# Output projection of two attention layers by three fp16 products, its operands halved by GpSimd

**Profile.** The page is one execution under the profiler, slowest core; times in us unless marked ns, Lnnn a source line. Parts: engine busy times, 40 slices in busy tenths (PEclk is TensorE's granted clock), DMA queues, the critical chain, the costliest instruction groups (busy, mean ns, idle before and its releaser), DMA issues.

```text
span 372.6 us, 9306 instructions; the slowest of 8 cores (362.1 to 372.6 us)
## 1 busy us (share of the span) xinstructions
PE 317.4 (85%) x3310; PEld 255.6 (69%) x3310; DVE 300.5 (81%) x933; ACT 242.1 (65%) x636; POOL 146.9 (39%) x208
## 2 busy tenths in 40 slices
PE   2479979697879999978978799999888977999893
PEld 1156646343858999968867489999767864888682
DVE  0286999978689999997385889999984677999964
ACT  3246554334379999997214699999985034799950
POOL 3182449146653222100165645555200347465201
PEclk9857999899999999999999699999999987899999
DMA  4749991000704544473000032532621000000000
GB/s 127 220 109 299 329 328 58 0 5 3 258 14 157 172 162 157 127 234 106 4 0 0 6 81 75 168 105 73 182 76 58 0 2 1 17 16 7 19 2 28
DMA packets 18846, 35.24 MB, mean 95 GB/s; under 512 B 3920, under 2 KB 10576, under 8 KB 17776
## 3 DMA queue, kind: packets, MB, share of 16 engines
q1 hardware_dynamic: 18224, 29.39, 26.6%
q10 hardware_dynamic: 576, 5.24, 3.9%
HBM read 31.99 MB, written 0.34 MB: 87 GB/s over the span
## 4 chain that ended last, share of the span: by engine, by line
PE 31%; DVE 28%; ACT 16%; issue 10%; POOL 6%; DMA 6%; SPq 1%; DVEq 0%; POOLq 0%; ACTq 0%
ACT over L1273 7%; PE bank L812 6%; PE bank L978 5%; ACT over L1283 4%; DVE over L1766 4%; DMA over<-in_experts_dram 3%; DVE over L1776 3%; PE bank L966 3%; PE bank L967 3%; DMA qB<-qT 3%; PE bank L839 2%; PE bank L733 2%; DVE x L1511 2%; DVE over L1403 2%; POOL rstd L543 1%
## 5 line engine op out<-in xcount | busy, mean ns | idle before, releaser
L1273 ACT ACTIVATE over<-over,nmax 128x512 f32<-128x512 f32 (+3 forms) x160 | 91.3, 574 | 4.1 <-DVE nmax L1766 4.1
L1766 DVE CUSTOM_DVE_ANT_0 over<-bank,bias_space,sn 128x512 f32<-128x512 f32 (+3 forms) x160 | 86.4, 555 | 5.6 <-PE bank L967 4.5
L1776 DVE SCALAR_TENSOR_TENSOR over<-bank,over 128x512 f16<-128x512 f32 (+1 forms) x128 | 73.6, 582 | 11.0 <-ACT over L1283 10.6
L1283 ACT ACTIVATE over<-bank 128x512 f16<-128x512 f32 (+1 forms) x128 | 65.6, 519 | 13.4 <-PE bank L978 12.5
L978 PE MATMUL bank<-ident,over 128*128 128x128 f32 x416 | 66.8, 279 | 7.0 <-DVE over L1776 5.6
L978 PEld LDWEIGHTS bank<-ident,over 128*128 128x128 f32 x416 | 48.0, 143 | 16.8 <-ACT over L1273 8.5
L966 PE MATMUL bank<-kh,qT 128*128 128x512 f16 (+3 forms) x160 | 49.3, 318 | 4.2 <-DMA qB<-qT 2.0
L967 PE MATMUL bank<-kl,qB 65*128 65x512 f16 (+3 forms) x160 | 49.6, 318 | 0.0
L647 POOL TENSOR_TENSOR qs<-qn,qs 128x512 f16<-128x512 f32 (+1 forms) x21 | 20.9, 996 | 56.8 <-DVE qs L1708 56.8
L997 PE MATMUL bank<-vh,over 128*128 128x64 f16 x416 | 41.4, 193 | 0.5 <-DVE over L1776 0.5
L999 PE MATMUL bank<-vh,over 128*128 128x64 f16 x416 | 41.4, 193 | 0.0
(11 more groups left out here) (175 smaller groups left out, 734.8 us busy)
## 6 DMA issues: line engine op xcount, KB each, us to landing
bias_space<-bias_rows SPq DMA_DIRECT2D x16, 512.0 KB, 4.5
bias_space<-in_bias_dram SPq DMA_DIRECT2D x4, 1280.0 KB, 14.5
bias_space<-in_bias_dram ACTq DMA_DIRECT2D x4, 1280.0 KB, 6.6
over<-in_experts_dram SPq DMA_DIRECT2D x10, 384.0 KB, 7.1
over<-in_L_cond_Wq_dram SPq DMA_DIRECT2D x2, 1024.0 KB, 7.7
over<-in_L_cond_Wout_dram SPq DMA_DIRECT2D x2, 1024.0 KB, 8.3
qB<-qT SPq DMA_DIRECT2D x14, 128.0 KB, 2.8
wq<-in_L_cond_Wq_dram SPq DMA_DIRECT2D x1, 1024.0 KB, 9.5
```

The costliest lines, as they stand in the source:

```text
L1273: nc.scalar.activation(w, w, ACT.Exp, bias=nmax[it.n % 2][:, t, h:h + 1], scale=-1.0, accum_out=rsum[it.n % 2][:, t, h:h + 1]).then_inc(ex ...
L1283: nc.scalar.activation(prh[h][:, at:at + n], psT[number % 2][:, 0:n], ACT.Copy, scale=PROB_SCALE).then_inc(prT_high, 1)
L1766: vec.tensor_tensor_reduce(pr[h][:, offs[t]:offs[t] + n], psS[number % 3][:, 0:n], bt, negd, sn[it.n % 2][:, t, h:h + 1], ALU.add, ALU.min ...
L1776: vec.scalar_tensor_tensor(prl[h][:, at:at + n], psT[number % 2][:, 0:n], PROB_SCALE, prh[h][:, at:at + n], ALU.mult, ALU.subtract).then_i ...
```

**Timings so far.**

| quantity | value |
|---|---|
| time, median of 3 runs | 374.76 us (371.92 to 379.08) |
| the profiled execution's own time | 374.36 us |
| its span, slowest core | 372.6 us |
| busy: PE, DVE, ACT, POOL | 317.4, 300.5, 242.1, 146.9 us |
| layer 0, pairs, from 107 to 167 us: ACT, PE, DVE, POOL busy of 60 | 59.59, 56.96, 55.48, 14.14 us |
| layer 0, tail, from 167 to 188 us: PE, DVE, ACT, POOL busy of 21 | 19.36, 13.38, 10.23, 1.66 us |
| layer 1, pairs, from 213 to 273 us: ACT, DVE, PE, POOL busy of 60 | 57.88, 57.66, 56.37, 29.29 us |
| layer 1, tail, from 275 to 296 us: PE, DVE, ACT, POOL busy of 21 | 19.57, 12.58, 9.18, 1.80 us |

**Reference program.**

```python
xn = layernorm(x, g_in)
q = (xn @ Wq).reshape(b, n, H, DH).transpose(0, 2, 1, 3)
k, v = split(xn @ Wkv)                      # null key and value put ahead
sim = einsum('bhid,bjd->bhij', q, k) + bias # causal and padding mask
attn = softmax(sim, axis=-1)
out = einsum('bhij,bjd->bhid', attn, v)
out = out.transpose(0, 2, 1, 3).reshape(b, n, H * DH)
x = x + layernorm(out @ Wo, g_out)          # Wo: 1024 x 256
```

**Change tried.** In layers 0 and 1, pairs 0 to 6 of the projection are now three fp16 products each: high half of the heads by high half of the weights, high by low, low by high. Pair 7 and layer 2 stay fp32. GpSimd makes the halves: per pair a cast and a subtraction for the heads (128 x 512), and, during the pairs of layer 0, for both layers' weights, a scaling by 64, a cast and a subtraction for each pair (128 x 256). The heads are held at 16 times their value; the norm that follows takes its epsilon accordingly. outT is cut to two alternating slots and one for pair 7 (layer 2 keeps one for each pair), so ScalarE's copy waits for the halving two pairs back.

```diff
--- before.py
+++ after.py
@@ -50,6 +50,8 @@
 VALUE_SCALE = 16.0
 WEIGHT_SCALE = 64.0
 NORM_SCALE = 32.0
+
+OUT_SCALE = 16.0
 N_BIAS = 4
 N_WLOAD, N_W16 = 5, 6
 
@@ -211,7 +213,10 @@
         brow_own = first.take(ROW, H)
 
         after = Space()
-        outT = after.take(PAIRS * S).rearrange("p (k n) -> p k n", k=PAIRS)
+
+        outT_space = after.take(4 * S)
+        outT_slots = outT_space.rearrange("p (k n) -> p k n", k=4)
+        outT_own = outT_space.rearrange("p (k n) -> p k n", k=PAIRS)
         pr = [after.take(CAUSAL) for _ in range(2)]
         prh = [after.take(CAUSAL // 2).bitcast(F16) for _ in range(2)]
         prl = [after.take(CAUSAL // 2).bitcast(F16) for _ in range(2)]
@@ -220,6 +225,8 @@
             wq.append(after.take(KC * H * DH).rearrange("p (k n) -> p k n", k=KC))
             wkv.append(after.take(KC * 2 * DH).rearrange("p (k n) -> p k n", k=KC))
             wo.append(after.take(PAIRS * D).rearrange("p (k n) -> p k n", k=PAIRS))
+        wo16 = [after.take((PAIRS - 1) * D).bitcast(F16).rearrange("p (k c n) -> p k c n", k=PAIRS - 1, c=2) for _ in range(2)]
+        o16 = after.take((PAIRS - 1) * S).bitcast(F16).rearrange("p (k c n) -> p k c n", k=PAIRS - 1, c=2)
 
         bank = [ctx.enter_context(nc.psum_tensor(f"bank{n}", [P, 512], F32)) for n in range(8)]
         psS, psT, psO, psQ, psX = bank[0:3], bank[3:5], bank[5], bank[6], bank[7]
@@ -310,6 +317,10 @@
         o_ready = sem("o_ready")
         oT_done = sem("oT_done")
         oT_copied = sem("oT_copied")
+        oT_high = sem("oT_high")
+        oT_halved = sem("oT_halved")
+        wo_step = sem("wo_step")
+        wo_halved = sem("wo_halved")
 
         expert_loaded = [sem(f"expert_loaded{n}") for n in range(NE)]
         bias_loaded = [sem(f"bias_loaded{n}") for n in range(N_BIAS)]
@@ -385,6 +396,11 @@
 
             tiles = ap.rearrange("p (t n) -> p t n", n=P)
             return tiles if layer == 0 else tiles[:, :, ::-1]
+
+        def outT(layer, k):
+            if layer == 2:
+                return outT_own[:, k]
+            return outT_slots[:, 3 if k == PAIRS - 1 else k % 2]
 
         def out_tiles(layer, t=0):
 
@@ -531,11 +547,13 @@
             nc.gpsimd.tensor_copy(ident16[:], ident[:]).then_inc(consts_ready, 1)
             steps = [10]
 
-            def rsqrt(number, src, tmp, dst, mult=None, least=None):
+            wo_steps = [0]
+
+            def rsqrt(number, src, tmp, dst, mult=None, least=None, eps=LN_EPS):
 
                 pool.wait_ge(rsq_in, number + 1)
                 if mult is None:
-                    nc.gpsimd.tensor_scalar(tmp, src, LN_EPS, None, ALU.add).then_inc(pool_step, 1)
+                    nc.gpsimd.tensor_scalar(tmp, src, eps, None, ALU.add).then_inc(pool_step, 1)
                 else:
                     nc.gpsimd.tensor_scalar(tmp, src, mult, least, ALU.mult, ALU.max).then_inc(pool_step, 1)
                 steps[0] += 1
@@ -592,7 +610,10 @@
 
             def between(n):
                 for kind, layer, t in RSQ:
-                    if (kind == "out" and layer == n - 1) or (kind == "ln" and layer == n):
+                    if kind == "out" and layer == n - 1:
+                        held = OUT_SCALE * (WEIGHT_SCALE if layer < 2 else 1.0)
+                        rsqrt(rsq(kind, layer, t), mv[:, t, 1:2], rtmp[:, t:t + 1], rstd[:, t:t + 1], eps=LN_EPS * held ** 2)
+                    elif kind == "ln" and layer == n:
                         rsqrt(rsq(kind, layer, t), mv[:, t, 1:2], rtmp[:, t:t + 1], rstd[:, t:t + 1])
                     elif kind == "nk" and layer == n:
                         rsqrt(rsq(kind, layer), nss[:, 0:1], nss[:, 1:2], nss[:, 2:3], 1.0, 1e-24)
@@ -651,15 +672,46 @@
                     if it and it.n >= 2:
                         bias_mask(it.n)
 
+                def halve_heads(it):
+
+                    if not it or it.n == PAIRS - 1:
+                        return
+                    pool.wait_ge(oT_copied, it.count(1, 1))
+                    number = (PAIRS - 1) * layer + it.n + 1
+                    nc.gpsimd.tensor_copy(o16[:, it.n, 0], outT(layer, it.n)).then_inc(oT_high, 1)
+                    pool.wait_ge(oT_high, number)
+                    nc.gpsimd.tensor_tensor(o16[:, it.n, 1], outT(layer, it.n), o16[:, it.n, 0], ALU.subtract).then_inc(oT_halved, 1)
+
+                def halve_out_weights(which, k):
+                    pool.wait_ge(out_weights_loaded[which], 32)
+                    w = wo[which][:, k, :]
+                    nc.gpsimd.tensor_scalar(w, w, WEIGHT_SCALE, None, ALU.mult).then_inc(wo_step, 1)
+                    wo_steps[0] += 1
+                    pool.wait_ge(wo_step, wo_steps[0])
+                    if k == PAIRS - 1:
+                        return
+                    nc.gpsimd.tensor_copy(wo16[which][:, k, 0], w).then_inc(wo_step, 1)
+                    wo_steps[0] += 1
+                    pool.wait_ge(wo_step, wo_steps[0])
+                    nc.gpsimd.tensor_tensor(wo16[which][:, k, 1], w, wo16[which][:, k, 0], ALU.subtract).then_inc(wo_halved, 1)
+
                 def raw_body(before2, before, it, after, after2):
                     q_low_half(after)
                     next_bias(after2)
+                    if it:
+                        for which in range(2):
+
+                            halve_out_weights(which, (it.n + PAIRS - 1) % PAIRS)
+                    if before2:
+                        halve_heads(before2.ahead(-1))
 
                 def body(before2, before, it, after, after2):
                     q_rsqrt_norm(before2)
                     q_norm(before2)
                     q_low_half(before2)
                     q_squares(before)
+                    if before2:
+                        halve_heads(before2.ahead(-3))
 
                 def short_body(before2, before, it, after, after2):
                     q_squares(before2)
@@ -668,6 +720,9 @@
                     q_low_half(before2)
 
                 positions(layer, (raw_body, body, short_body)[layer])
+                if layer == 1:
+                    halve_heads(Item(1, 5))
+                    halve_heads(Item(1, 6))
             between(3)
 
         @block.tensor
@@ -807,10 +862,18 @@
                     if t == 1:
 
                         pe.wait_ge(masked, tiles_before(layer + 1))
+                tile = slice(t * P, (t + 1) * P)
                 for k in range(summed[layer][t], upto):
-                    pe.wait_ge(oT_copied, PAIRS * layer + k + 1)
-                    ins = pe.matmul(y_rows(t), outT[:, k, t * P:(t + 1) * P], wo[layer][:, k, :],
-                                    start=(k == 0), stop=(k == PAIRS - 1))
+                    if layer == 2 or k == PAIRS - 1:
+                        pe.wait_ge(oT_copied, PAIRS * layer + k + 1)
+                        ins = pe.matmul(y_rows(t), outT(layer, k)[:, tile], wo[layer][:, k, :],
+                                        start=(k == 0), stop=(k == PAIRS - 1))
+                        continue
+                    pe.wait_ge(oT_halved, (PAIRS - 1) * layer + k + 1)
+                    pe.wait_ge(wo_halved, 2 * (PAIRS - 1))
+                    for half, (o_half, w_half) in enumerate(((0, 0), (0, 1), (1, 0))):
+                        ins = pe.matmul(y_rows(t), o16[:, k, o_half, tile], wo16[layer][:, k, w_half, :],
+                                        start=(k == 0 and half == 0), stop=False)
                 if upto == PAIRS:
                     ins.then_inc(proj_done, 1)
                 summed[layer][t] = upto
@@ -1296,9 +1359,12 @@
                     if not it:
                         return
                     act.wait_ge(oT_done, it.count(1, 1))
-                    nc.scalar.activation(outT[:, it.n, 0:tiles * P].rearrange("p (t n) -> p t n", n=P),
+                    if layer < 2 and it.n < PAIRS - 1:
+
+                        await_(act, oT_halved, (PAIRS - 1) * layer + it.n - 1)
+                    nc.scalar.activation(outT(layer, it.n)[:, 0:tiles * P].rearrange("p (t n) -> p t n", n=P),
                                          turned(layer, psX[:, 0:tiles * P]), ACT.Identity,
-                                         bias=nvT[:], scale=1 / (PROB_SCALE * VALUE_SCALE)).then_inc(oT_copied, 1)
+                                         bias=nvT[:], scale=OUT_SCALE / (PROB_SCALE * VALUE_SCALE)).then_inc(oT_copied, 1)
 
                 def bulk_loads(it):
 
@@ -1454,6 +1520,7 @@
                 step(vec.tensor_copy(maskv[:], mask8[:]))
                 link(vec.tensor_tensor(kscale[:, 1:3, :], kscale[:, 1:3, :], qscale[:], ALU.mult))
                 step(vec.tensor_scalar(maskv[:], maskv[:], 1.0, MASK, ALU.subtract, ALU.mult))
+                step(vec.tensor_scalar(nvT[:], nvT[:], OUT_SCALE, None, ALU.mult))
                 link(vec.tensor_scalar(kscale[:, 1:3, :], kscale[:, 1:3, :], NORM_SCALE, None, ALU.mult))
 
             def hidden(e):
```

**Outcome.** Change in run time: +7.1%.

The changed kernel takes 399.84 us (median of 4, 399.16 to 400.89) where the kernel before, beside it, takes 374.5 us (median of 4). In many executions, of the kernel before too, the cores of one die ran at a lower granted clock and took longer; ratios and comparisons from here on use the executions, or the dies, without that. So compared, the changed kernel takes 1.0705 times as long, with a 95% interval of 1.0626 to 1.0784. 373.2 us was forecast, with a range to 377.5. The profiled execution after took 400.89 us, with a span of 399.1 us. Where no core is named, rows of the changed kernel are from its core 4 and rows of the kernel before from its core 3, the slowest of each.

A forecast was written before the change was run, and what follows sets the result against it. Pairs were taken as bound by ScalarE and DVE, with PE heading the chain of waits only in the tails of layers 0 and 1; saving 0.6 to 0.8 us per layer, about 1.5 us, gave 373.2 us, range 370.0 to 377.5.

The forecast's parts named there:

- The step that failed: Layer 1 pairs: GpSimd's 2.1 us for heads fall into gaps of 1.89 us and a second like it; pairs keep pace.
- The gain of the products: Tails of layers 0 and 1: 0.10 us saved per changed product, six to eight counting per layer, about 1.5 us together.
- GpSimd's costs: Layer 0 position, GpSimd idle 6.42 us: two weight chunks 4.0 us and a pair of heads 2.1 us just fit.
- the way to be slower that the forecast named: Layer 0: GpSimd costs half again as much, falls 3 us behind per full position; 10 us lost; 0.09 for over 2% slower.

**Why the prediction was wrong.**

The forecast was a small gain, 373.2 us; measured were 399.84 us, 7% more than before.

**The main cause** is a wait on GpSimd in layer 1. GpSimd takes its instructions in the order in which they are written. The change puts the halving of a finished pair's heads, which needs ScalarE's copy of them, between the squaring and the scaling of a later pair's queries. At that place in the order the copy is not yet made; it is the last thing that ScalarE does in a position, that is, in one round of the loop over pairs of heads. GpSimd stands at the halving (6.24 us the first time), the scaling stands behind it although its own input had been ready 6.4 us before it began, and VectorE, ScalarE and TensorE run out of work. Four positions grew from 9.21 us to between 14.07 and 16.54 us. With only this wait added to the kernel before, and no work, the time rose by 18.8 us to 393.32 us. With all the work kept and the halving moved one position later, so that the copy was there, the time was 0.9946 (0.9893 to 1.0) of the kernel before. The Trainium skill, in "Trainium Architecture — The Big Picture", section "Inside one NeuronCore", says that engines have their own instruction streams and meet only through semaphores; the traces agree, and show the other side of it: 30.4 us of one stream standing at one semaphore.

**The step that failed** read: the heads' 2.1 us fall into GpSimd's gaps in layer 1, the halves are ready before TensorE asks, so the pairs keep their pace. It compared the length of the work with the length of the gap, and asked when the result is needed. It did not ask when the input is there. The trace of the kernel before holds the answer. It shows GpSimd around such a gap, and ScalarE's first copy of heads in layer 1, both from its timeline:

```profile
228.73 1.04 POOL L612 TENSOR_TENSOR qsq<-qraw 128x512 f32<-128x512 f32 x1
231.65 0.25 POOL L623 TENSOR_SCALAR qss<-qss 128x8 f32<-128x8 f32 x1 [1.89 <-DVE qss L1694]
```

```profile
235.26 0.68 ACT L1299 ACTIVATE over<-bank,nvT 128x512 f32<-128x512 f32 x1
```

GpSimd's gap after the squares is over at 231.65 us, and the first pair's heads are copied at 235.94 us. The instruction that would use the gap could not have started within it. From 231.65 to 235.94 us is 4.3 us, and the halving comes on top: some 6 us by which the scaling would come late, in a position where GpSimd's other wait had 1.97 us to give. In the changed kernel that wait still took 0.54 us, and the first long position grew by 4.9 us.

**The rest of the loss** adds up roughly. The wait alone cost 18.8 us. With it alone the four long positions took 53.4 us together on the slowest core, in the changed kernel 61.7 us on its slowest: 8.3 us more. Four halvings of 1.85 us stand inside the loop there, 7.4 us; no run isolated the remaining 0.9 us. The pairs of layer 0 grew by 0.8 us in the mean of the eight cores (44.2 to 45.0 us over six query subtractions), and by 1.7 us on core 0 (106.55 to 150.12 us before, 107.13 to 152.39 us after). The tails, the stretches of the projection at the end of each layer, gained 2.3 us. With the mean for layer 0 that is 25.6 us, and 25.3 us was measured. So close a sum is partly luck: the first term is one execution, and the layer 0 term differs by over 1 us from core to core.

**The gain of the products** was right in kind and forecast somewhat small: three fp16 products took 0.33 us where one fp32 product took 0.43 us, as forecast, and both tails together gained 2.3 us instead of 1.5 us. At 0.10 us a product, as an estimate, some eleven products of a layer counted, where the forecast had six to eight. With the halving one position later the time was 0.5% under the kernel before, but the interval reaches 1.0, so a gain of the whole kernel is not shown.

**GpSimd's costs** were sized rightly: 4.05 us for halving two chunks of weights (4.0 forecast), 1.85 us for a pair of heads (2.1 forecast). So the way to be slower that the forecast named, GpSimd too slow for layer 0 and 384 us, did not come about: it kept 0.85 us to spare in a position. The time came from the order of its instructions, a way to be slower that the forecast did not have.

**Left open:** why the long positions differ. The first took 14.07 us on every core. On core 4 the others took 15.10, 16.03 and 16.54 us, on the other seven about 16.6, 15.2 and 16.1 us. On core 4 the granted clock in the four was 1.00, 0.84, 0.82 and 0.71, so the longer ones go with more time at TensorE's lower clock, but no run isolated that.

**What to carry to other kernels.**

Before work is put on an engine that looks idle, ask of each new instruction when its last input is made, at that place in the engine's order, and what stands behind it in the queue. Idle time can be filled only by work whose inputs are there while the gap lasts; if they come later, a wait of some us on an engine that looked idle holds back everything behind it, and where the next round needs that, it comes back in every round. The cure here was not less work, only one position of lag.

**What the runs showed of the hardware.**

GpSimd's work lengthened small VectorE operations. Timeline of layer 0 after, both engines:

```profile
144.34 1.16 POOL L683 TENSOR_TENSOR over<-over 128x512 f16<-128x512 f32 x1
...
144.44 1.09 DVE L1860 TENSOR_TENSOR pn<-rsum,pn 128x8 f32<-128x8 f32 x1
```

An operation on 128x8 that took 0.16 us in the kernel before (mean of six in layer 0) took 1.09 us and ended at 145.53 us, just after GpSimd's subtraction (145.50 us). The mean of six in layer 0 rose from 161 to 584 ns: three of them stayed at 0.15 or 0.16 us. The Trainium skill, in "SBUF — State Buffer", section "SBUF: two separate sides", says that a VectorE operation with two inputs in SBUF and a GpSimd operation that reads SBUF take a shared pair of ports in turns, each for its whole length; this row agrees. That it is what lengthened the positions of layer 0 from 9.03 to 9.33 us is likely. In the profiled execution of the changed kernel, cores 2, 6 and 7 had one late position of layer 0 in which the operation kept its 0.16 us, and that position took 8.88 us. With the change in layer 0 alone, and half the weight work, all six took 0.15 to 0.17 us on cores 0 and 6, and full positions took 9.02 or 9.03 us. No run changed only this.

TensorE ran at its lower clock behind the stalls. Windows of the changed kernel, core 4 (us, busy of each engine, granted clock, DMA share, GB/s):

```profile
216.00:298.00 82.00, 61.93 (x755) 53.40 (x753) 53.14 (x179) 55.06 (x157) 35.55 (x36) 0.85 0.27 80
244.50:246.70 2.20, 2.16 (x17) 1.61 (x18) 2.20 (x8) 2.20 (x8) 1.87 (x2) 0.50 0.01 6
```

After 4.43 us without work TensorE ran at 0.50, its 1.2 GHz, from 244.50 to 246.70 us, and still at 0.50 from 247.20 to 247.40 us. Behind the next two stalls, again of 4.43 us, it stayed there for longer: it was still at 0.50 from 263.70 to 264.20 us and from 280.00 to 280.50 us. A product of 512 columns whose record is 0.38 us long at full clock took 0.61 us there. From 216 to 298 us, with the long positions of layer 1 in it, the granted clock was 0.85; with the halving one position later it was 1.00 on core 0 (216 to 272 us). What the lower clock cost in time, no run isolated.
